# Attention and feed-forward, 2 x 2048 tokens: shared PSUM banks used last in a slot, masking and row maximum in one VectorE operation, a quarter of the transposed P tiles copied by VectorE

**Profiler page.** The page is one execution under the profiler, slowest core; times in us unless marked ns, Lnnn a source line. Parts: engine busy times, 40 slices in busy tenths (PEclk is TensorE's granted clock), DMA queues, the critical chain, the costliest instruction groups (busy, mean ns, idle before and its releaser), DMA issues.

```text
span 1180.2 us, 17570 instructions
## 1 busy us (share of the span) xinstructions
PE 1099.3 (93%) x5988; PEld 870.7 (74%) x5988; DVE 550.1 (47%) x1032; ACT 415.1 (35%) x1379; POOL 329.9 (28%) x340
## 2 busy tenths in 40 slices
PE   7778979888798978999999999999999999999998
PEld 6455657556565656888888888888888888888887
DVE  5657677686876763443323323323323323324212
ACT  2567777677787753111111111111111111111110
POOL 2354445353554566980200200200200200200100
PEclk9969999899998988999999999999999999999999
DMA  8010211212121323512002002101101101100100
GB/s 312 11 35 29 90 55 64 72 63 71 54 90 63 99 72 119 185 36 77 31 1 74 34 0 71 36 0 67 40 0 63 44 0 58 49 0 20 52 1 36
DMA packets 46182, 67.01 MB, mean 57 GB/s; under 512 B 4272, under 2 KB 17072, under 8 KB 46128
## 3 DMA queue, kind: packets, MB, share of 16 engines
q1 hardware_dynamic: 45696, 66.34, 17.0%
q10 hardware_dynamic: 432, 0.01, 0.0%
HBM read 49.56 MB, written 16.78 MB: 56 GB/s over the span
## 4 chain that ended last, share of the span: by engine, by line
PE 75%; DVE 11%; ACT 6%; issue 5%; DMA 1%; POOL 1%; DVEq 1%; SPq 0%; ACTq 0%
PE bank L455 22%; PE bank L456 22%; PE bank L457 22%; ACT pr L691 6%; PE bank L504 4%; DVE neg_max L866 3%; PE bank L483 3%; PE bank L515 2%; DVE xn L761 2%; DVE qT L773 1%; DVE xT_lo L767 1%; PE bank L525 1%; DVE sc L853 1%; DVE row_inv L841 1%; DVE stats L751 1%
## 5 line engine op out<-in xcount | busy, mean ns | idle before, releaser
L735 ACT ACTIVATE h_raw<-bank,b_col 128x512 f32<-128x512 f32 x128 | 88.2, 690 | 592.7 <-PE bank L457 592.7
L885 DVE CAST h_hi<-h_raw 128x512 fp32r<-128x512 f32 x128 | 65.0, 507 | 457.2 <-ACT h_raw L735 457.2
L691 ACT ACTIVATE pr<-sc,neg_max 128x128 f32<-128x128 f32 x512 | 198.9, 391 | 61.3 <-DVE neg_max L866 59.2
L455 PE MATMUL bank<-w_chunk,h_lo 128*128 128x512 f32 x512 | 200.5, 392 | 0.0
L455 PE MATMUL bank<-xT_hi,w_chunk 128*128 128x512 f32 x512 | 199.9, 390 | 0.0
L456 PE MATMUL bank<-xT_lo,w_chunk 128*128 128x512 f32 x512 | 199.5, 390 | 0.0
L457 PE MATMUL bank<-xT_hi,w_chunk 128*128 128x512 f32 x512 | 199.5, 390 | 0.0
L457 PE MATMUL bank<-w_chunk,h_hi 128*128 128x512 f32 x512 | 199.3, 389 | 0.0
L456 PE MATMUL bank<-w_chunk,h_hi 128*128 128x512 f32 x512 | 199.2, 389 | 0.0
L950 POOL TENSOR_TENSOR pr<-pr,row_inv 128x512 f32<-128x512 f32 x128 | 133.1, 1040 | 217.6 <-DVE row_inv L841 217.6
L941 POOL TENSOR_TENSOR res<-res,b_row 128x512 f32<-128x512 f32 x32 | 45.4, 1450 | 409.9 <-DMA res<-x_between 409.9
(11 more groups left out here) (60 smaller groups left out, 1345.5 us busy)
## 6 DMA issues: line engine op xcount, KB each, us to landing
xn<-in_x SPq DMA_DIRECT2D x32, 256.0 KB, 2.6
res<-in_x SPq DMA_DIRECT2D x32, 256.0 KB, 2.8
x_between<-res SPq DMA_DIRECT2D x32, 256.0 KB, 2.0
xn<-x_between SPq DMA_DIRECT2D x32, 256.0 KB, 2.7
w_stage<-in_w SPq DMA_DIRECT2D x32, 256.0 KB, 3.6
res<-x_between SPq DMA_DIRECT2D x32, 256.0 KB, 3.1
out<-res SPq DMA_DIRECT2D x32, 256.0 KB, 2.2
mask_sb<-in_mask SPq DMA_DIRECT2D x8, 256.0 KB, 3.2
```

Source lines behind the costliest of these rows:

```text
L455: pe.matmul(out_ap, a_lo, b_hi, start=start, stop=False)
L691: last = act.activation(pr[:, j, t, :], sc[:, j, t, :], ACT.Exp, bias=neg_max[:, j, t:t + 1], accum_out=row_sum[:, j, t:t + 1])
L735: act.activation(h_raw[:, m % 2, :], UP_BANK[m % 2][:, :], ACT.Relu, bias=b1_col[:, m:m + 1]).then_inc(relued, 1)
L885: dve.tensor_copy(h_hi[:, m % 2, :], h_raw[:, m % 2, :]).then_inc(hi_done, 1)
```

**Starting point.**

- device time, median of 3 runs: 1181.02 us (1180.19 to 1181.83)
- profiled execution: its time, its span: 1182.14 us, 1180.2 us
- TensorE (PE) matmul busy: 1099.3 us, 93%
- VectorE (DVE) busy: 550.1 us, 47%
- ScalarE (ACT) busy: 415.1 us, 35%
- GpSimd (POOL) busy: 329.9 us, 28%
- mean granted TensorE clock: 0.965 of full speed

**Computes.**

```python
# x: (2, 2048, 512); ctx: (2, 128, 512); mask: (2, 1, 2048, 128) int32; all weights f32
def xattn(q, k, v, mask):              # 16 heads of 32, 128 keys
    qh, kh, vh = heads(q @ Wq.T + bq), heads(k @ Wk.T + bk), heads(v @ Wv.T + bv)
    scores = einsum('bhqd,bhkd->bhqk', qh, kh) / sqrt(32)
    scores = where(mask == 0, -1e9, scores)
    out = einsum('bhqk,bhkd->bhqd', softmax(scores, axis=-1), vh)
    return merge_heads(out) @ Wo.T + bo
x = x + xattn(layernorm(x), ctx, ctx, mask)
x = x + relu(layernorm(x) @ W1 + b1) @ W2 + b2     # inner width 2048
```

**Patch.** The transposed P tile comes two slots after its head, not three, and in each slot TensorE issues the projection steps first and the users of the ring (P V, transposed P, transposed x) last. The steps of the jobs are dealt to the slots anew. VectorE no longer copies under a predicate and then reduces: four `tensor_tensor_reduce` operations for each head, one for each token tile, add a mask bias to the scores, negate them and reduce by the minimum, which is the negated maximum; ScalarE's exponential then takes the scores with scale -1. The bias is made by GpSimd once a block from the integer mask, in its place in SBUF, and the GpSimd fills of `sc` go. The transposed P tile of the second head of each group is copied to `pT` by VectorE, the other three by ScalarE, and ScalarE computes the exponentials of a slot ahead of the copies. VectorE does the work for x and for P V ahead of the job outputs. The masked value is -3.0e38 in place of -1e9. The data leaves no row fully masked.

```diff
-LAG = 3
+LAG = 2
-MASKED = -1000000000.0
+MASKED = -3.0e38
 STEPS = {
-    0: [("q", 1, 0, 2)], 1: [("q", 1, 2, 4), ("q", 2, 0, 1)], 2: [("q", 2, 1, 4)], 3: [("o", 0, 0, 1)],
-    4: [("o", 0, 1, 2)], 5: [("o", 0, 2, 4), ("q", 3, 0, 1)], 6: [("q", 3, 1, 3)], 7: [("q", 3, 3, 4)],
-    8: [("o", 1, 0, 1)], 9: [("o", 1, 1, 3)], 10: [("o", 1, 3, 4), ("o", 2, 0, 2)], 11: [("o", 2, 2, 3)],
-    12: [("o", 2, 3, 4)], 13: [("q0", 0, 0, 3)], 14: [("q0", 0, 3, 4), ("o", 3, 0, 2)], 15: [("o", 3, 2, 4)],
+    0: [("q", 1, 0, 1)], 1: [("q", 1, 1, 4)], 2: [("q", 2, 0, 2)], 3: [("q", 2, 2, 4), ("o", 0, 0, 1)],
+    4: [("o", 0, 1, 2)], 5: [("o", 0, 2, 4), ("q", 3, 0, 1)], 6: [("q", 3, 1, 2)], 7: [("q", 3, 2, 4)],
+    8: [("o", 1, 0, 1)], 9: [("o", 1, 1, 3)], 10: [("o", 1, 3, 4), ("o", 2, 0, 1)], 11: [("o", 2, 1, 3)],
+    12: [("o", 2, 3, 4)], 13: [("q0", 0, 0, 3)], 14: [("q0", 0, 3, 4), ("o", 3, 0, 1)], 15: [("o", 3, 1, 4)],
 }
-X_SLOTS = {6: 0, 7: 1, 8: 2, 9: 3}
+X_SLOTS = {7: 0, 8: 1, 9: 2, 11: 3}
-PV_SLOTS = {3: 3, 7: 0, 11: 1, 15: 2}
-STATS_SLOTS = {1: (0,), 2: (1,), 3: (2, 3)}
+PV_SLOTS = {2: 3, 6: 0, 10: 1, 14: 2}
+STATS_SLOTS = {0: 0, 1: 1, 2: 2, 3: 3}
-APPLY_SLOTS = {5: (0,), 6: (1,), 7: (2, 3)}
+APPLY_SLOTS = {5: 0, 6: 1, 7: 2, 9: 3}
+DVE_TURN = 1
...
             def scores(blk, c):
-                wait(pe, masked, blk.at(UNITS, TILES * c))
+                wait(pe, maxed, blk.at(UNITS, TILES * c))
...
                         scores(blk, c)
-                    if u in PV_SLOTS and not (blk.first and PV_SLOTS[u] == GROUPS - 1):
-                        p_v(blk, PV_SLOTS[u], late_by=int(PV_SLOTS[u] == GROUPS - 1))
-                    if blk.first and u == LAG:
-                        pe.wait_ge(v_ready, B)
-                    if not (blk.first and u < LAG):
-                        turn(blk, u)
                     for kind, which, k0, k1 in STEPS[u]:
...
                         job_steps(blk.job(kind, which), JOB_BANK[blk.bank(kind, which)], kind, which, k0, k1, blk)
...
+                    if blk.pv(u):
+                        p_v(blk, PV_SLOTS[u], late_by=int(PV_SLOTS[u] == GROUPS - 1))
+                    if not (blk.first and u < LAG):
+                        turn(blk, u)
                     if u in X_SLOTS:
                         t = X_SLOTS[u]
                         x_turn(ring(blk, "x", t), t, blk.x_no(t) + 1)
...
                 for t in range(TILES):
                     last = act.activation(pr[:, j, t, :], sc[:, j, t, :], ACT.Exp, bias=neg_max[:, j, t:t + 1],
-                                          accum_out=row_sum[:, j, t:t + 1])
+                                          scale=-1.0, accum_out=row_sum[:, j, t:t + 1])
...
                 for u in range(UNITS):
-                    if u in PV_SLOTS and blk.pv(u):
+                    exps(blk, u)
+                    if blk.pv(u):
                         oT_out(blk, u)
-                    if not (blk.first and u < LAG):
+                    if not (blk.first and u < LAG) and (u - LAG) % 4 != DVE_TURN:
                         pT_out(blk, u)
-                    exps(blk, u)
...
             def late(blk, u):
+                if blk.pv(u):
+                    oT_low(blk, u)
+                if u in X_SLOTS:
+                    t = X_SLOTS[u]
+                    x_lo(blk.x_no(t), RING_BANK[RING.index(("x", t)) % 2], t, 1 - blk.b)
                 for kind, which, job, n in blk.jobs(u):
...
-                if u in X_SLOTS:
-                    t = X_SLOTS[u]
-                    x_lo(blk.x_no(t), RING_BANK[RING.index(("x", t)) % 2], t, 1 - blk.b)
...
+            def pT_out(blk, slot):
+                of, u = blk.unit(slot - LAG)
+                c, j = divmod(u, 4)
+                dve.wait_ge(turned, of.at(UNITS, u + 1))
+                wait(dve, pv_done, of.at(GROUPS, c - 1))
+                dve.tensor_copy(pT[:, c % 2, j, :],
+                                RING_BANK[RING.index(("turn", slot - LAG)) % 2][:, :]).then_inc(pT_by_dve, 1)
...
                 dve.sem_inc(passed, 1)
-                dve.copy_predicated(sc[:, j], mask_sb[:, blk.b],
-                                    S_BANK[j][:, :].rearrange("p (t k) -> p t k", k=KEYS)).then_inc(masked, 1)
+                for t in range(TILES):
+                    last = dve.tensor_tensor_reduce(
+                        sc[:, j, t, :], S_BANK[j][:, t * KEYS:(t + 1) * KEYS], mask_bias[:, blk.b, t, :],
+                        -1.0, 3.4e38, ALU.add, ALU.min, neg_max[:, j, t:t + 1])
+                last.then_inc(maxed, 1)
...
                     if not (blk.first and u == 0):
                         invert(*blk.unit(u - 1))
-                    dve.wait_ge(masked, blk.at(UNITS, u + 1))
-                    dve.tensor_reduce(neg_max[:, j, :], sc[:, j], AX.X, ALU.max, negate=True).then_inc(maxed, 1)
...
-                    if u in PV_SLOTS and blk.pv(u):
-                        oT_low(blk, u)
+                    if (u - LAG) % 4 == DVE_TURN and not (blk.first and u < LAG):
+                        pT_out(blk, u)
...
-            def fill(t):
-                pool.memset(sc[:, t], MASKED).then_inc(filled, 1)
+            def make_bias(blk):
+                pool.wait_ge(in_mask[blk.b], blk.i * 16 + 16)
+                pool.sem_inc(seen, 1)
+                pool.tensor_scalar(mask_bias[:, blk.b], mask_sb[:, blk.b], 0.0, MASKED, ALU.is_equal,
+                                   ALU.mult).then_inc(bias_made, 1)
...
-                    if u > UNITS - TILES and not blk.last:
-                        fill(u - 1 - (UNITS - TILES))
-                    if u == 0 and not blk.first:
-                        fill(TILES - 1)
+                    if u == UNITS - 1 and not blk.last:
+                        make_bias(Block(blk.i + blk.b, 1 - blk.b))
```

More of the change, by code:

```diff
@@ L54 @@
 WARM_UP = 52
-LAG = 3
+LAG = 2
 STAGE = 3
 EPS = 1e-5
-MASKED = -1000000000.0
+MASKED = -3.0e38
 STEPS = {
[4 rows of a table removed]
[4 rows of a table added]
 }
-X_SLOTS = {6: 0, 7: 1, 8: 2, 9: 3}
+X_SLOTS = {7: 0, 8: 1, 9: 2, 11: 3}
 JOBS = [(slot, kind, which) for slot in range(UNITS) for kind, which, _, end in STEPS[slot] if end == KC]
-PV_SLOTS = {3: 3, 7: 0, 11: 1, 15: 2}
-STATS_SLOTS = {1: (0,), 2: (1,), 3: (2, 3)}
+PV_SLOTS = {2: 3, 6: 0, 10: 1, 14: 2}
+STATS_SLOTS = {0: 0, 1: 1, 2: 2, 3: 3}
 RSTD_SLOT = 4
-APPLY_SLOTS = {5: (0,), 6: (1,), 7: (2, 3)}
+APPLY_SLOTS = {5: 0, 6: 1, 7: 2, 9: 3}
 BIAS_SLOTS = {1: 0, 3: 1, 6: 2, 9: 3}
+DVE_TURN = 1
 COPIES = {0: (0, 1), 1: (2,), 2: (3,), 3: ()}
-V_SLOTS = {1: 0, 2: 1}
+KV_SLOTS = {0: "k", 1: "v"}
 WO_SLOTS = {6 + n: n for n in range(2 * KC)}
@@ L235, in build @@
         pT = sb("pT", [P, 2, 4, BLOCK])
+        mask_at = top[0]
         mask_sb = sb("mask_sb", [P, 2, TILES, KEYS], I32)
+        mask_bias = sb("mask_bias", [P, 2, TILES, KEYS], at=mask_at)
         end_a = top[0]
@@ L280, in build @@
         pT_ready = sem("pT_ready")
+        pT_by_dve = sem("pT_by_dve")
         x_hi_done = sem("x_hi_done")
@@ L287, in build @@
         wq_ready = sem("wq_ready")
-        masked = sem("masked")
         maxed = sem("maxed")
@@ L302, in build @@
         passed = sem("passed")
+        seen = sem("seen")
         zeroed = sem("zeroed")
         made = sem("made")
-        filled = sem("filled")
+        bias_made = sem("bias_made")
         scaled = sem("scaled")
@@ L383, in attention @@
                 if not blk.last:
-                    wait(sp, masked, blk.at(UNITS))
+                    wait(sp, maxed, blk.at(UNITS))
                     sp.dma_start(mask_sb[:, 1 - b], mask_v[1 - b, blk.i + b]).then_inc(in_mask[1 - b], 16)
@@ L484, in x_turn, with pT_wait @@
                 last.then_inc(x_done, 1)
+            def pT_wait(blk, u):
+                c, j = divmod(u, 4)
+                if j == DVE_TURN:
+                    wait(pe, pT_by_dve, blk.at(GROUPS, c + 1))
+                else:
+                    wait(pe, pT_ready, blk.at(3 * GROUPS, 3 * c + j + 1 - int(j > DVE_TURN)))
             def ring(blk, kind, which):
@@ L490, in ring @@
                 if before[0] == "turn":
-                    wait(pe, pT_ready, blk.at(UNITS, before[1] + 1 - back * UNITS))
+                    pT_wait(blk, before[1] - back * UNITS)
                 elif before[0] == "pv":
@@ L521, in p_v @@
                 of = blk.prev() if late_by else blk
-                pe.wait_ge(pT_ready, of.at(UNITS, TILES * (c + 1)))
+                pe.wait_ge(pT_ready, of.at(3 * GROUPS, 3 * (c + 1)))
+                pe.wait_ge(pT_by_dve, of.at(GROUPS, c + 1))
                 for j in range(4):
@@ L584, in attention @@
                         job_steps(blk.job(kind, which), JOB_BANK[blk.bank(kind, which)], kind, which, k0, k1, blk)
+                    if blk.first and KV_SLOTS.get(u) == "k":
+                        k_product(2)
+                        k_product(3)
+                    if blk.first and KV_SLOTS.get(u) == "v":
+                        pe.wait_ge(in_v, 16)
+                        v_product(0)
```

(61 more changed lines are left out.)

**Outcome.** The edit saved 2.3% of the run time.

| | before | after |
|---|---|---|
| device time, median | 1180.61 us (1176.18 to 1181.83, 4 runs) | 1151.63 us (1150.79 to 1152.54, 4 runs) |
| ratio | | 0.9765, 95% interval 0.9738 to 0.9792 |
| span of the profiled execution | 1180.2 us | 1150.3 us |
| TensorE busy, share of the span | 1099.3 us, 93% | 1080.8 us, 94% |
| VectorE / ScalarE busy | 550.1 / 415.1 us | 523.8 / 393.1 us |

The account below looks back on a forecast made before the run. No engine was full in attention, a loop set the pace; the bound left was TensorE, about 7 us idle a block. Half back, 8 x 3.6 = 29 us, gave 1181 - 29 = 1152 us, range 1130 to 1177 us.

Parts of the forecast that it names:

- central step: In attention, exponential, inverse and maximum form a 2.51 us loop per head; the change takes the 0.69 us maximum out.
- even with copy and reduction: On VectorE in attention, four fused operations of 0.25 to 0.35 us replace 0.738 + 0.664 us a head, about even.
- The way to "slower": In attention, fused operations of 0.5 us or more fill VectorE, 49 us a block: about 1190 us; slower had chance 0.11.
- The steps about order: In attention, ScalarE's exponentials no longer stand behind a transposed tile and TensorE fills waits with projection steps; no separate size.
- idle term: In attention, half of TensorE's about 7 us idle per block comes back, 3.6 us: 8 x 3.6 = 29 us.

**Why the prediction was right, and where its steps were off.**

Beside the fused mask and maximum, the change holds a new order: the transposed P tile two slots after its head, not three, the users of the shared banks last in a slot, the projection steps dealt anew, exponentials ahead of copies on ScalarE, and a quarter of the P tiles copied by VectorE.

**The main cause is the place of the maximum.** The prediction's central step was that the maximum stands in a loop between two exponentials, and that attention runs faster once it is out of it. In the kernel before, VectorE took a head's maximum right behind the inverse of the head before, and the inverse waits for that head's exponential: exponential, inverse, maximum, exponential, 2.51 us a head. With these two neighbours on VectorE swapped and nothing else changed the kernel took 1158.9 us where it had taken 1179.1: 20 of the 28 to 29 us with no work saved. In the new order, with copy and maximum still separate, the same swap gave 22 us (1190.8 to 1168.9 us). The step holds. With the loop gone, the chain of work that ended last no longer runs through ScalarE (6% of the span before, 0% after) but through GpSimd, which scales P (1% before, 9% after).

**The fused operation is the whole change.** Put into the kernel before by itself it gave 1150.7 us, ratio 0.9764; the full change has 0.9765. It cuts the loop, since the maximum comes out one slot ahead, and it gives about 8 us beyond the swap in the old order. What these 8 us are made of is not settled. VectorE's time falls by about 0.4 us a head; the maximum is ready so early that ScalarE waited for one only once between 150 and 400 us, where after the swap it still did at 28 heads and before at 44; and the exponentials at the start of a group come sooner. Delaying just those by the 0.84 us of one head's four operations cost 3.3 us, with overlapping intervals, so that last part is small if it is there at all.

**The fused operation takes less of VectorE than was predicted.** The prediction took 0.25 to 0.35 us for each and called four of them even with copy and reduction. The trace has 285 ns for the operation, inside that estimate, and 83 ns for its accumulator read. But they overlap: starts follow each other by 0.21 us, 0.84 us a head against about 1.25 us. The way to "slower" that the prediction named, 0.5 us each, did not come about.
```profile
L876 DVE CUSTOM_DVE_ANT_0 sc<-bank,mask_bias 128x128 f32<-128x128 f32 x336 | 75.7, 285 | 21.1 <-PE bank L516 18.2 <-issue 2.7
...
L876 DVE DVE_READ_ACCUMULATOR2_ANT neg_max<- 128x1 f32 x336 | 27.8, 83 | 0.0
```
These are the two groups of the changed kernel, 150 to 400 us: busy time and mean ns, then idle before. The Trainium skill, page "VectorE: DVE Perf Modes", section "Two Vector instructions with no wait between them", says that an operation which also writes out its accumulator is two instructions; the trace agrees, 336 of each. The same page, section "The TRN2 errata", gives (N + 151)/0.96 ns for an fp32 `tensor_tensor` addition and confirms it at 512 and 2048 elements. Worked out from it for 128 columns, as an estimate, that is 291 ns; this operation, another one and with one input in PSUM, took 285 ns.

**The steps about order brought nothing.** The prediction also counted on ScalarE's exponentials ahead of the transposed tiles and on TensorE filling its waits with projection steps. The runs tested them as one bundle, the new order. Under the fused operation the new order gave 1151.6 us and the old one 1150.7. Under a separate maximum, taken in front of the inverse, the new order is slower, 1168.9 against 1158.9 us. Why is shown in part only; the shorter lag was never run alone. Two waits of TensorE grew there between 150 and 400 us: the product of P and V waited for ScalarE's copies of P 13.1 us in the new order and 0.2 us in the old one, and the transposition waited for GpSimd, which waits for the inverse, 6.1 us and 0.8 us. For P and V, first in the new order and then in the old one (us in total, times, longest):
```profile
PE bank L538 <- ACT pT L695: 13.1, 10, 1.4
```
```profile
PE bank L525 <- ACT pT L683: 0.2, 1, 0.2
```
A longer line on VectorE in front of the inverse made the new order worse. With every separate maximum taken a slot ahead, right behind its copy, two of them stand in front of the inverse at the start of a group. There TensorE waited 1.3 us for GpSimd at an ordinary start of a block, where it waited 0.75 us with one maximum in front, and the kernel took 1197.5 us, not 1168.9. Eight such starts make up only about 5 of these 29 us; the rest was not traced to its places. That the fused operation evens the new order out by shortening this line (eight of them take 1.7 us) fits this, but no run shows it alone: with it the wait at these places was 0.63 to 0.77 us, hardly below 0.75. VectorE's share of the P copies is no help either: with all of them on ScalarE the kernel took 1148.1 us, ratio 0.9743 against 0.9765, too close to call.

**The sum was right by offsetting errors.** It had half of TensorE's idle time in attention back, 8 x 3.6 = 29 us. From the first to the last scores, idle time fell by 15.7 us only, 65.4 to 49.7 us. TensorE's busy time in that stretch, for which the prediction had no term, fell by 20.1 us, 349.3 to 329.2 us, and made it 35.8 us. Then 2.1 us went back ahead of the first scores and 3.9 us between the last scores and the feed-forward. So the size of the idle term was about twice too large, the term of the clock was missing, and that the total came within 1 us is luck. The busy time fell with the same 5988 matmuls in the whole kernel: they ran at a higher granted clock, 0.95 against 0.73 from 50 to 100 us and 0.99 against 0.95 from 100 to 350 us.

Less waiting and a higher clock need not go together. With the swap in the new order TensorE was idle 83.0 us of the span, 2.1 us more than in the kernel before, and yet its busy time was 12.6 us less (1086.7 against 1099.3) at a higher mean clock, 0.982 against 0.965. The fused operation reached the same time in both orders, with 65.6 us idle and 1084.3 us busy in the old and 69.5 and 1080.8 us in the new. No run held the clock or the idle time fixed, so how the gain splits between them by cause stays open.

**What to carry to other kernels.**

When no engine is full, look for a loop across two engines in the timeline and ask which link need not be there: an in-order engine that does "inverse of the last head, then maximum of the next" ties the two heads together, and swapping the two gave 20 of the 28 us that the new fused operation gave. Neither the length nor the number of waits at one place ranks kernels: ScalarE's wait for the maximum rose from 26.8 to 50.0 us while the kernel became 29 us faster and the waits fell from 44 to 21, but the run with the fewest waits of those with a separate maximum, 19, was also the slowest, at 1197.5 us. Such a count tells whether a loop is closed; whether that pays, only the time tells. And try a reordering without the other parts of a change before counting it as a gain: here it gave nothing under the fused operation and cost 10 us under a separate maximum.

**What the runs showed of the hardware.**

- The clock. In the kernel before, TensorE's matmuls of 512 columns start 0.23 us apart near 268.6 us. Then it is idle for 2.38 us, until 271.60 us:
```profile
268.59 0.39 PE L456 MATMUL bank<-wo_lo,oT_hi 128*128 128x512 f32 x1
268.82 0.40 PE L457 MATMUL bank<-wo_hi,oT_hi 128*128 128x512 f32 x1
271.60 1.11 PE L483 MATMUL bank<-ident,xn 128*128 128x128 f32 x4 [2.38 <-DVE xT_lo L767]
```
  It runs at half speed (the 1.2 GHz level) in 272.7 to 274.5 us, before it is back at full (2.4 GHz) in 275 to 278 us. The stretches of that trace, granted clock third from the right:
```profile
272.70:274.50 1.80, 1.80 (x8) 1.61 (x7) 1.17 (x3) 1.50 (x5) 1.80 (x2) 0.50 0.21 71
275.00:278.00 3.00, 3.00 (x19) 2.52 (x17) 1.47 (x3) 2.82 (x12) 1.04 (x1) 1.00 0.31 77
```
  Here a wait of TensorE was followed by slow matmuls, so a wait cost more than its own length. Of the 29.9 us that the change took off the span, 18.5 us are shorter busy time of TensorE.
- Eight VectorE instructions of 128 columns or fewer (four fused operations, four accumulator reads) take less of the engine, 0.84 us, than two of 512 columns, 1.25 us, since each short one starts while the one before still lasts.
- GpSimd's conversion of the integer mask to a bias took 1.94 us for 512 columns, where the fp32 to fp32r conversion of 512 columns took 0.66 us. It happens once a block and replaces four fills of 0.525 us, so GpSimd's time is about even. VectorE hardly waited for it in the changed kernel, 1.0 us once, but 14.0 us over 7 block starts in the run with the fused operation alone and the first exponential of each group delayed.
```profile
L970 POOL TENSOR_SCALAR mask_bias<-mask_sb 128x512 f32<-128x512 int32 x5 | 9.7, 1937 | 0.0
...
L987 POOL TENSOR_SCALAR w_chunk<-w_stage 128x512 fp32r<-128x512 f32 x4 | 2.7, 664 | 4.0 <-DMA w_stage<-in_w 4.0
```
